# A GNN layer on one core: a round of TensorE between a product and its use, histogram ids in PSUM, and three groups' loads issued before the fit is known

### What is the reference?

```python
# x (50000, 128), src and dst (50000,), edge_attr_16 (50000, 16); dst ascending
edge_input = jnp.concatenate([x[src], x[dst], edge_attr], axis=-1)
h = jax.nn.silu(edge_input @ eW1 + eb1)
m_ij = jax.nn.silu(h @ eW2 + eb2)
agg = jax.ops.segment_sum(m_ij, src, num_segments=x.shape[0])
node_input = jnp.concatenate([x, agg], axis=-1)
update = jax.nn.silu(node_input @ nW1 + nb1) @ nW2 + nb2
out = _layernorm(x + (x + update), axis=-1)
```

### What was edited?

The products h, m and q of a group are made one round of TensorE later each than the input they need: in round g TensorE does h of g, m of g - 1 and q of g - 2, and turns the inputs of g + 2. h has two PSUM banks, q one, and the self product one for each half; the look-up is copied to SBUF by ScalarE before VectorE uses it. The ids that the histogram is compared with lie in PSUM as float32, no longer in SBUF as float16. `windows` and `edge_rows` no longer serve as homes of the histogram's comparisons (13 homes, 17 before). The edge rows and windows of groups 0 to 2 are loaded before the fit is waited for; their semaphores are raised once it is known and all six loads have landed. The last two fills are issued after the look-up copies of groups 0 and 1. The gathers lead by at least 8 groups, before 6, and GpSimd's two waits on the histogram (`PAUSES`) are gone. In the branch taken when the fit fails, the order changes as well; it isn't shown.

```diff
-PAUSES = 11, 20
...
-LEAD, SHORT = X_SRC + 2, 6
+LEAD, SHORT = X_SRC + 2, 8
...
-FILL = 8
+FILL, FILL_LAST = 8, 2
...
-        p_src, p_dst, p_h, p_m = bank[0], bank[1], bank[2], bank[3]
-        p_q = bank[4:6]
-        p_look, p_self = bank[6][:, 0:TILES * FINE], bank[7][:, 0:HALF]
+        p_src, p_dst, p_h, p_m, p_q = bank[0], bank[1], bank[2:4], bank[4], bank[5]
+        p_self = [b[:, 0:HALF] for b in bank[6:8]]
+        p_look = bank[7][:, HALF:HALF + TILES * FINE]
+        p_ids = bank[7]
         p_count, p_fit = bank[0:4], bank[6][0:1, 0:P]
...
+        look_in = [sb(f"look_in{s}", [P, TILES * FINE]) for s in range(2)]
...
-            coarse_ids = tmp("coarse_ids", [P, COARSES], F16)
...
-                               (windows[:, :].bitcast(F16), WINDOWS * SPAN * D * 4), (edge_rows, ROWS_IN * 6 * GROUP),
...
+            def window_rows(g):
+
+                at = sp.value_load(first_row[0:1, g:g + 1], min_val=0, max_val=N + FRONT)
+                return x_wide[bass.ds(at, SPAN * P), :].rearrange("(j p) d -> p j d", p=P)
+
+            for g in range(ROWS_IN):
+                sp.dma_start(edges[g], edges_dram[g].partition_broadcast(P)).then_inc(s_ahead, 16)
+                sp.dma_start(window[g], window_rows(g)).then_inc(s_ahead, 16)
             sp.wait_ge(s_fits_i, 1)
             fit = sp.value_load(fits_i[0:1, 0:1], min_val=0, max_val=1)
+            sp.wait_ge(s_ahead, 32 * ROWS_IN)
...
-                load_windows(0)
-                for g in range(-3, GROUPS):
+                for g in range(ROWS_IN):
+                    sp.sem_inc(s_edges[g], 16)
+                    sp.sem_inc(s_window[g], 16)
+                load_windows(ROWS_IN)
+                for g in range(GROUPS):
                     load_edges(edges_dram[min(g + 3, GROUPS - 1)], g + 3)
                     load_windows(g + WINDOWS)
-                    if g >= 0:
-                        load_attr(g + 3)
+                    if g >= 2:
+                        load_attr(g + 1)
                     serve_attr(g)
                     serve_self(g)
             with sp.Else():
                 pass_on_gathered(0)
...
-                if g == PAUSES[0]:
-                    pool.wait_ge(s_count_mm, COLS // CHUNK - HOMES)
-                if g == PAUSES[1]:
-                    pool.wait_ge(s_count_mm, COLS // CHUNK)
                 gather_src(g)
...
                 wait(pe, s_is_coarseT, g + 1)
-                wait(pe, s_pos, g)
+                wait(pe, s_look_in, g)
...
-                wait(pe, s_xT_in[i % SELF], loads_in(SELF, i))
-                wait(pe, s_u0, halves_before(i) + a)
+                if a == 0:
+                    wait(pe, s_xT_in[i % SELF], loads_in(SELF, i))
+                    wait(pe, s_u0, halves_before(i - 1) + 1 if i > 0 else 0)
+                else:
+                    wait(pe, s_u0, halves_before(i))
+                    wait(pe, s_look_in, min(g + 2, GROUPS))
                 cols = halves(self_block(i))[a]
-                nc.tensor.matmul(p_self[:, 0:cols.stop - cols.start], w_self[:], xT_in[i % SELF][:, cols], start=True, stop=True
-                                 ).then_inc(s_self_mm, 1)
+                nc.tensor.matmul(p_self[a][:, 0:cols.stop - cols.start], w_self[:], xT_in[i % SELF][:, cols], start=True,
+                                 stop=True).then_inc(s_self_mm, 1)
+
+            def m_mm(g):
+
+                wait(pe, s_hT, g + 1)
+                wait(pe, s_mT, g)
+                nc.tensor.matmul(p_m, w_e2[:], hT[g % 2], start=True, stop=True).then_inc(s_m_mm, 1)
             def q_mm(g):
-                wait(pe, s_mT, g + 1)
-                wait(pe, s_q, 2 * (g - 1))
+                if g == GROUPS - 1:
+                    wait(pe, s_mT, GROUPS)
+                wait(pe, s_q, 2 * g)
                 for t in range(TILES):
-                    last = nc.tensor.matmul(p_q[g % 2][:, t * D:(t + 1) * D], mT[g % 2][:, t * P:(t + 1) * P], w_agg[:],
+                    last = nc.tensor.matmul(p_q[:, t * D:(t + 1) * D], mT[g % 2][:, t * P:(t + 1) * P], w_agg[:],
                                             start=True, stop=True)
                 last.then_inc(s_q_mm, 1)
-            pe.wait_ge(s_w_attr, 8)
+            def h_mm(g):
+
+                wait(pe, s_attr[g % ATTR], 16 * (g // ATTR + 1))
+                nc.tensor.matmul(p_h[g % 2], w_attr_hm[:], attr[g % ATTR][:], start=True, stop=False)
+                nc.tensor.matmul(p_h[g % 2], w_attr_l[0:PARTS, :], attr[g % ATTR][0:PARTS, :], start=False, stop=False)
+                wait(pe, s_xsT, g + 1)
+                nc.tensor.matmul(p_h[g % 2], w_src[:], xsT[g % 2], start=False, stop=False)
+                wait(pe, s_xdT, g + 1)
+                nc.tensor.matmul(p_h[g % 2], w_dst[:], xdT[g % 2], start=False, stop=True).then_inc(s_h_mm, 1)
+
             pe.wait_ge(s_before_tile, 1)
-            turn_src(0)
-            turn_dst(0)
-            look_up(0)
-            for g in range(GROUPS):
-                wait(pe, s_attr[g % ATTR], 16 * (g // ATTR + 1))
-                nc.tensor.matmul(p_h, w_attr_hm[:], attr[g % ATTR][:], start=True, stop=False)
-                nc.tensor.matmul(p_h, w_attr_l[0:PARTS, :], attr[g % ATTR][0:PARTS, :], start=False, stop=False)
-                wait(pe, s_xsT, g + 1)
-                nc.tensor.matmul(p_h, w_src[:], xsT[g % 2], start=False, stop=False)
-                wait(pe, s_xdT, g + 1)
-                nc.tensor.matmul(p_h, w_dst[:], xdT[g % 2], start=False, stop=True).then_inc(s_h_mm, 1)
-                turn_dst(g + 1)
+            for g in range(2):
+                turn_src(g)
+                turn_dst(g)
+                look_up(g)
+            for g in range(GROUPS + 2):
+                if g < GROUPS:
+                    h_mm(g)
+                turn_dst(g + 2)
+                if 1 <= g <= GROUPS:
+                    m_mm(g - 1)
                 self_mm(g, 0)
-                turn_src(g + 1)
-                if g > 0:
-                    q_mm(g - 1)
-                look_up(g + 1)
+                turn_src(g + 2)
+                if g >= 2:
+                    q_mm(g - 2)
                 self_mm(g, 1)
-                wait(pe, s_hT, g + 1)
-                nc.tensor.matmul(p_m, w_e2[:], hT[g % 2], start=True, stop=True).then_inc(s_m_mm, 1)
-            q_mm(GROUPS - 1)
+                look_up(g + 2)
             pe.wait_ge(s_q, 2 * GROUPS)
         def _(act):
             act.wait_ge(s_empty, 2)
-            for b, n in FILL_BLOCKS:
+
+            def fill(k):
+
+                b, n = FILL_BLOCKS[k]
                 act.dma_start(slot_rows(b, n), empty[:].unsqueeze(1).to_broadcast([P, n, BUCKETS_IN_BLOCK * ROW])
                               ).then_inc(s_fill, 16)
+
+            for k in range(len(FILL_BLOCKS) - FILL_LAST):
+                fill(k)
             act.wait_ge(s_weights, 16 * WEIGHT_LOADS)
             def copy_xd(g):
                 if g >= GROUPS:
                     return
                 wait(act, s_dst_turned, g + 1)
-                wait(act, s_h_mm, g - 1)
                 nc.scalar.copy(xdT[g % 2], p_dst).then_inc(s_xdT, 1)
             def copy_u0(g, a):
                 if SELF <= i < STORED:
                     wait(act, s_u0_out[i % SELF], u0_stored(i - SELF))
                 cols = halves(self_block(i))[a]
-                nc.scalar.copy(u0_of(i)[:, cols], p_self[:, 0:cols.stop - cols.start]).then_inc(s_u0, 1)
-
-            copy_xd(0)
-            for g in range(GROUPS):
+                nc.scalar.copy(u0_of(i)[:, cols], p_self[a][:, 0:cols.stop - cols.start]).then_inc(s_u0, 1)
+
+            def copy_look(g):
+
+                if g >= GROUPS:
+                    return
+                wait(act, s_look_mm, g + 1)
+                nc.scalar.copy(look_in[g % 2][:], p_look).then_inc(s_look_in, 1)
+
+            def make_h(g):
+
                 wait(act, s_h_mm, g + 1)
-                wait(act, s_m_mm, g - 1)
-                nc.scalar.activation(hT[g % 2], p_h, ACT.Silu, bias=b_e1[:, 0:1]).then_inc(s_hT, 1)
-                copy_xd(g + 1)
+                nc.scalar.activation(hT[g % 2], p_h[g % 2], ACT.Silu, bias=b_e1[:, 0:1]).then_inc(s_hT, 1)
+
+            def make_m(g):
+
+                wait(act, s_m_mm, g + 1)
+                nc.scalar.activation(mT[g % 2], p_m, ACT.Silu, bias=b_e2[:, 0:1]).then_inc(s_mT, 1)
+
+            for g in range(2):
+                copy_xd(g)
+                copy_look(g)
+                fill(len(FILL_BLOCKS) - FILL_LAST + g)
+            for g in range(GROUPS + 1):
+                if g < GROUPS:
+                    make_h(g)
+                copy_xd(g + 2)
+                if g >= 1:
+                    make_m(g - 1)
                 copy_u0(g, 0)
+                copy_look(g + 2)
                 copy_u0(g, 1)
-                wait(act, s_m_mm, g + 1)
-                wait(act, s_q_mm, g - 1)
-                nc.scalar.activation(mT[g % 2], p_m, ACT.Silu, bias=b_e2[:, 0:1]).then_inc(s_mT, 1)
```

(59 more changed lines are left out.)

### What did one profiled run look like?

How to read it: one execution, slowest core, us unless ns; L and a number is a source line. 1 busy time by engine, 2 the same in 40 slices (tenths; PEclk the granted TensorE clock), 3 DMA queues, 4 the chain that set the end, 5 groups by cost and what they waited for, 6 DMA issues and landing times.

```text
span 1348.7 us, 21002 instructions
## 1 busy us (share of the span) xinstructions
PE 1095.9 (81%) x6237; PEld 803.5 (60%) x6237; DVE 781.0 (58%) x2880; ACT 468.4 (35%) x846; POOL 1053.0 (78%) x1268
## 2 busy tenths in 40 slices
PE   2831999999999999986775887778875999999994
PEld 2820666666556555554453555545553998888884
DVE  8981667655555555552342354434432688788885
ACT  0000223333333333332221222222221577677774
POOL 8877777777777777777777777777776588899996
PEclk9999999999999999998887888988888899999997
DMA  9999877888878777876466576676642799999993
GB/s 333 376 413 409 250 211 215 250 259 255 255 211 265 225 242 238 248 234 207 140 199 198 146 213 202 213 215 202 207 118 85 252 411 409 410 409 410 401 410 136
DMA packets 202523, 353.56 MB, mean 262 GB/s; under 512 B 25281, under 2 KB 108801, under 8 KB 202406
## 3 DMA queue, kind: packets, MB, share of 16 engines
q1 hardware_dynamic: 155782, 231.77, 51.1%
q0 software_dynamic: 25024, 52.10, 13.5%
q10 hardware_dynamic: 21600, 68.32, 12.9%
HBM read 225.81 MB, written 126.28 MB: 261 GB/s over the span
## 4 chain that ended last, share of the span: by engine, by line
POOL 47%; PE 19%; issue 17%; DMA 8%; DVE 6%; SPq 2%; ACT 0%; POOLq 0%; ACTq 0%
POOL table L587 23%; POOL ring L539 17%; PE psum L780 4%; POOL windows L662 4%; DMA ring<-table 3%; PE psum L706 3%; DMA edge_rows<-edges_dram 2%; PE psum L737 2%; DVE work L952 2%; PE psum L795 2%; PE psum L751 2%; PE psum L762 2%; PE psum L753 1%; DMA ring<-x_d,idx_src 1%; POOL windows L642 1%
## 5 line engine op out<-in xcount | busy, mean ns | idle before, releaser
L539 POOL DMA_INDIRECT ring<-x_d,idx_src x391 | 410.1, 1049 | 119.1 <-issue 118.8
L587 POOL DMA_INDIRECT table<-qs,pos x391 | 387.1, 990 | 119.1 <-issue 117.0
L1055 DVE COPY work<-psum 128x512 f32<-128x512 f32 x98 | 67.8, 691 | 344.8 <-PE psum L694 344.8
L706 PEld LDWEIGHTS psum<-work,windows 128*128 128x128 f32 x980 | 172.6, 194 | 119.7 <-issue 103.5
L706 PE MATMUL psum<-work,windows 128*128 128x256 f32 (+1 forms) x980 | 192.5, 344 | 49.8 <-DVE work L1064 49.5
L780 PE MATMUL psum<-work,ring 128*128 128x80 f32 x1250 | 157.9, 281 | 30.8 <-DVE work L1120 26.1
L780 PEld LDWEIGHTS psum<-work,ring 128*128 128x128 f32 x1250 | 149.3, 196 | 40.4 <-issue 22.7
L694 PE MATMUL psum<-ident,ring 128*128 128x128 f32 x392 | 66.4, 297 | 104.9 <-DMA ring<-x_d,idx_src 94.0
L838 ACT ACTIVATE work<-psum,b_e 128x512 f32<-128x512 f32 x98 | 67.3, 687 | 181.5 <-PE psum L753 181.5
L694 PEld LDWEIGHTS psum<-ident,ring 128*128 128x128 f32 x392 | 51.2, 152 | 127.0 <-DMA ring<-x_d,idx_src 102.8
L729 PE MATMUL psum<-xT_in,w_self 128*128 128x320 f32 x314 | 123.6, 477 | 1.0 <-DMA xT_in<-xT_d 1.0
(11 more groups left out here) (137 smaller groups left out, 1592.6 us busy)
## 6 DMA issues: line engine op xcount, KB each, us to landing
ring<-table SPq DMA_DIRECT2D x79, 528.0 KB, 10.6
table<-empty ACTq DMA_DIRECT2D x9, 4224.0 KB, 42.6
edge_rows<-edges_dram SPq DMA_DIRECT2D x98, 384.0 KB, 6.3
windows<-x_wide_d SPq DMA_DIRECT2D x98, 320.0 KB
xT_in<-xT_d SPq DMA_DIRECT2D x78, 320.0 KB
out<-windows ACTq DMA_DIRECT2D x78, 320.0 KB, 6.2
u_dram<-u_out SPq DMA_DIRECT2D x64, 320.0 KB, 4.0
own_x<-x_d SPq DMA_DIRECT2D x48, 320.0 KB, 7.8
```

Of the source, the lines that this page charges most:

```text
L539: pool.indirect_dma_start(rows, None, x[:, :], bass.IndirectOffsetOnAxis(ap=idx[:, g * TILES + t:g * TILES + t + 1], axis=0)).then_inc(don ...
L587: pool.indirect_dma_start(table[:, :], bass.IndirectOffsetOnAxis(ap=pos[:, g * TILES + t:g * TILES + t + 1], axis=0), q[g % Q][:, t, :], None,
L706: last = nc.tensor.matmul(p_dst[:, tiles], window[g % WINDOWS][:, j, :], pick[g % 2][:, places], start=j == 1, stop=j == 4, skip_group_che ...
```

### How fast was the old version?

| what | value |
|---|---|
| time, median of 3 runs | 1349.7 us (1349.12 to 1349.82) |
| the profiled execution's own time | 1351.35 us |
| its span | 1348.7 us |
| busy in the span: PE, PEld, DVE, ACT, POOL | 1095.9, 803.5, 781.0, 468.4, 1053.0 us |
| chain that ended last, by engine | POOL 47%, PE 19%, issue 17%, DMA 8%, DVE 6% |

### What was predicted before the run?

GpSimd was taken to bound the kernel from its start to the last scatter at 1038.3 us; 12 of 18 us saved are kept, so 1349.7 - 12 = 1337.7 us. Predicted 1338 us, 1331 to 1347 us in 8 of 10 cases.

### Faster or slower?

The edit hardly moved the run time (+0.13%).

| | before | after |
|---|---|---|
| median | 1350.23 us (32 runs) | 1351.98 us (32 runs) |
| ratio to before | 1 | 1.0013 (95%: 1.0007 to 1.0018) |
| span of the profiled execution | 1348.7 us | 1351.1 us |
| first scatter, last scatter | 168.9, 1038.3 us | 166.7, 1037.7 us |
| from the last scatter to the end | 310.4 us | 313.4 us |

A forecast was written before the change was run, and what follows sets the result against it.

The forecast's parts named there:

- a gain of 12 us: Whole kernel: of 18 us taken off GpSimd's stream, 12 us are kept, as the first scatter starts at 157 us.
- GpSimd's stream is shortened by the ids in PSUM: Histogram, leading gathers: 28 slots of 1.89 us become 1.25 us, 18 us off; gathers end near 150.5, not 168.9 us.
- The early loads land near 127 us: Start of the kernel: with two fills (7.9 MB, 19 us) moved behind them, the edge loads land near 127 us.
- q of group 0 near 155 us: Before the first scatter: q comes a round later after its products, all three edge loads in, and follows near 155 us.
- The two deferred fills: Start of the kernel: two fills, 7.9 MB or 19 us at 410 GB/s, go behind the early edge loads.
- The fills as the gate of the first scatter, at 155 to 160 us: Fills issued near 132 and 140 us land near 155 to 160 us; the first scatter waits for them, taken as 157 us.
- The strongest way to a slower kernel: Edge loads still land near 145 us, q of group 0 near 172 us, time about 1353 us; slower overall had 0.07.
- Nothing new waits behind the start: Loop after the start: GpSimd 8.5 us a group, TensorE less than 8; the gathers' lead of 8 groups covers the longer chain.

### Why was the prediction wrong?

The changed kernel takes 1.0013 of the time before; a gain of 12 us was forecast. **The main cause: 17 of the 19 us that GpSimd saved were spent waiting for q of the first group, which the deeper pipeline puts behind the loads and comparisons of groups 3 to 5 and TensorE's work on the rows of groups 3 and 4.** q of group 0 was copied at 165.2 us, 15.5 us later than in the old kernel, and the first scatter started 1.5 us behind that copy, at 166.7 instead of 168.9 us. The 2.2 us that were left went in the loop (1.6 us longer) and behind the last scatter (3.0 us longer), by the two profiled spans.

- **GpSimd's stream is shortened by the ids in PSUM: right.** The forecast was 18 us; the leading gathers ended 19 us earlier. With that line alone changed, the old kernel took 1334.4 us, 0.9878 of before. A gather beside the histogram took 0.94 instead of 1.59 us, while one comparison kept its 1.97 us. The Trainium skill, "SBUF — State Buffer", section "SBUF: two separate sides", states that VectorE and GpSimd share a pair of SBUF ports, that whichever starts first holds it for its whole instruction, and that a VectorE operation with two SBUF inputs counts against a GpSimd operation that reads SBUF. The trace agrees as to which comparison is in the way: the gathers took 1.59 us beside the one with both operands in SBUF, and then started 1.89 us apart, the pace of the comparisons themselves, and 0.94 us beside the one with an operand in PSUM. The ids were float32 there and float16 before, but a gather beside an addition of two float32 tiles in SBUF took 1.38 us.
- **The early loads land near 127 us: right.** VectorE opened group 0 at 127.5 us.
- **q of group 0 near 155 us: this step failed.** It was worked out as one round more than before, with the loads of groups 0 to 2 in. In the program, q of group 0 comes after the rows of group 4 on TensorE and is copied after the comparison of group 5 on VectorE. The old kernel needed only the third group, and copied q 4.4 us after comparing it. With all fills at the start, as in the old kernel, and each of the first groups passed on by itself, the new order still took 21 us from the third group to q, and its first scatter came at 167.2 us, where the old order with the same ids had 151.7. Putting q at the head of its round, with its copy ahead of the comparison and m ahead of the next rows, took 4.9 us of those 15.5 back.
- **The two deferred fills were seen behind the early loads, but not ahead of the next ones.** The edge rows of groups 4 and 5 took 19 and 21 us from their request to the comparison that waited for them, where the median to landing is 5.7; VectorE waited 8.4 and 3.2 us for them.
- **The fills as the gate of the first scatter, at 155 to 160 us: wrong.** With both issued at 125 instead of 132 and 138 us, the first scatter came at 166.5 instead of 166.7 us and the ratio was 1.0014. In all kernels in which GpSimd waited there, it started 1.53 to 1.54 us after the copy of q started.
- **The strongest way to a slower kernel was half right.** It named a late q of group 0, but for loads landing at 145 us. That happened when all fills were put back at the start (q at 170.5 us, 1357.6 us in all). In the kernel as changed the loads landed early and q was late all the same.
- **Nothing new waits behind the start: nearly right.** From first to last scatter the loop took 871.0 us, before 869.4. That is 8.9 us a group on average, not the 8.5 us of the prediction, which used that number only to say that nothing waits. The part behind the last scatter took 313.4 us, before 310.4; in the variants of the changed kernel it took 311.8 to 314.4, with the ids alone 310.9. Behind the last scatter VectorE's waits for rows of the table grew from 39.6 to 47.7 us; why, and so what costs these 1 to 4 us, was not tried and stays open. So does what holds the other 10.6 us of the first q: the depth itself, the requests for the fourth group's rows (made only once the first groups are passed on), or both. No run had the old depth with the early loads.

### What carries over to other kernels?

A deeper pipeline costs its depth once, at the fill: count what stands in program order ahead of the first result that the bottleneck engine consumes, on every engine, and which loads that pulls in. When a bottleneck engine is sped up ahead of its first consumer wait, find the slack of each thing it waits for there; here it was nearly 18 us for q (copied at 149.65 us, where the first scatter started at 168.9), and the two parts of one change spent it twice. A transfer that is moved out of the way of the first loads is in the way of the next.

### What did the runs show of the hardware?

- Where one operand of a VectorE comparison lies goes with the pace of GpSimd's indirect gathers: 1.89 us from start to start with both in SBUF (two kernels), 1.25 us with one in PSUM (seven kernels); the comparison took 1.97 us either way. The ids were float16 in SBUF and float32 in PSUM; that float32 is not what frees the gathers is argued from one other gather, which took 1.38 us beside an addition of two float32 tiles in SBUF.
- 384 KB of edge rows, requested behind one and behind two fills of some 4 MB on another queue, were in use 19 and 21 us after their request; the median to landing is 5.7 us.
- GpSimd started its scatter 1.53 to 1.54 us after VectorE had started a copy of 0.69 us, in seven kernels: 0.85 us lie between the end of the one and the start of the other.
